# One block for five stages, each opening interleaved with the last steps of the stage in front

**Profiler page.** One profiled execution on the slowest core, in us unless ns is written; L12 is line 12 of the kernel. 1 busy time (PEld: TensorE's weight loads), 2 busy tenths in 40 slices (PEclk: granted clock), 3 DMA queues, 4 the chain that ended last, 5 costly groups with the idle time before them and its releaser, 6 DMA issues. The chain is left out here.

```text
span 848.5 us, 14412 instructions
## 1 busy us (share of the span) xinstructions
PE 731.6 (86%) x4116; PEld 463.1 (55%) x4116; DVE 523.1 (62%) x1672; ACT 512.7 (60%) x1328; POOL 217.2 (26%) x405
## 2 busy tenths in 40 slices
PE   0629895897799999999589999999599399999997
PEld 0218784896566666666345545553489345544553
DVE  3578995487577777876435555542598445555542
ACT  0515552475588888888256666666377266666664
POOL 0062445100234444343301221200531311111100
PEclk9976867599699999999779999999699699999999
DMA  9600000000000000000000000000000000000000
GB/s 266 126 0 1 0 0 1 1 1 2 1 1 1 0 0 0 0 0 1 2 0 1 2 1 0 0 1 1 0 2 0 1 0 8 7 7 6 7 6 13
DMA packets 2115, 9.85 MB, mean 12 GB/s; under 512 B 276, under 2 KB 1432, under 8 KB 1560
## 3 DMA queue, kind: packets, MB, share of 16 engines
q1 hardware_dynamic: 2072, 9.34, 4.2%
HBM read 8.29 MB, written 1.05 MB: 11 GB/s over the span
## 5 line engine op out<-in xcount | busy, mean ns | idle before, releaser
L1237 ACT ACTIVATE ff_h<-psum,par 128x512 f32<-128x512 f32 x256 | 174.4, 687 | 106.7 <-PE psum L1161 104.9
L1171 PE MATMUL psum<-ff_h,par 128*64 128x512 f32 x512 | 139.6, 624 | 0.1
L962 ACT ACTIVATE l_pr<-psum,l_nm 128x256 f32<-128x256 f32 x256 | 118.2, 481 | 14.5 <-DVE l_nm L993 14.3
L1160 PE MATMUL psum<-xh,w_hl 128*128 128x512 f32 x256 | 115.8, 452 | 0.0
L1161 PE MATMUL psum<-xl,w_hl 128*128 128x512 f32 x256 | 102.8, 402 | 0.0
L990 DVE TENSOR_REDUCE l_sm<-psum 128x4 f32<-128x1024 f32 x64 | 78.4, 1224 | 22.6 <-PE psum L875 21.5
L1331 DVE TENSOR_TENSOR ff_part<-psum,ff_yb 128x512 f32<-128x512 f32 x48 | 33.2, 692 | 93.8 <-ACT ff_yb L1228 93.6
L1160 PEld LDWEIGHTS psum<-xh,w_hl 128*128 128x128 f32 x256 | 49.4, 193 | 71.8 <-ACT ff_h L1237 66.5
L596 POOL TENSOR_TENSOR rstd<-ve,neg_half 128x4 f32<-128x4 f32 (+1 forms) x40 | 35.5, 886 | 207.5 <-DVE ve L591 207.5
L875 PE MATMUL psum<-l_kk,l_qq 64*128 64x256 f32 x512 | 74.8, 413 | 1.9 <-ACT l_pr L962 1.4
L888 PE MATMUL psum<-l_pr,l_wz 128*64 128x256 f32 x512 | 69.3, 392 | 1.3 <-POOL l_wz L1051 1.3
(11 more groups left out here) (204 smaller groups left out, 1481.2 us busy)
## 6 DMA issues: line engine op xcount, KB each, us to landing
w_raw<-weights SPq DMA_DIRECT2D x2, 1508.0 KB, 26.3
xf<-x_feat SPq DMA_DIRECT2D x2, 1024.0 KB, 9.6
par<-small SPq DMA_DIRECT2D x1, 1312.0 KB
T<-x_tok SPq DMA_DIRECT2D x1, 1024.0 KB, 15.7
out<-T SPq DMA_DIRECT2D x8, 128.0 KB, 1.8
con<-consts SPq DMA_DIRECT2D x1, 499.5 KB
w_raw<-weights SPq DMA_DIRECT2D x2, 96.0 KB
vm<-vmem SPq DMA_DIRECT2D x1, 2.0 KB
```

The source lines that it names most:

```text
L962: last = nc.scalar.activation(pr[c][:, u, :], unit(c % 2, u), ACT.Exp, bias=nm[c][:, u:u + 1], scale=SCALE, accum_out=z[c][:, u:u + 1])
L1160: nc.tensor.matmul(HP[i % 2], w, xh[p][:, :], start=True, stop=False)
L1171: nc.tensor.matmul(Y[g % 2][u * C:(u + 1) * C, :], w2[:, b * C:(b + 1) * C], f["h"][(2 * m + u) % 4][:, :], start=(m % HB == 0), stop=(m % ...
L1237: nc.scalar.activation(f["h"][j % 4][:, :], HP[j % 2], ACT.Gelu, bias=b1[:, block_of(j):block_of(j) + 1]).then_inc(s_["gelu"], 1)
```

**Timings so far.**

| | us |
|---|---|
| time before, median of 3 runs (lowest to highest) | 850.85 (849.14 to 852.48) |
| the profiled execution, its own time | 850.31 |
| its span | 848.5 |
| PE busy in the span | 731.6 (86%) |
| DVE busy | 523.1 (62%) |
| ACT busy | 512.7 (60%) |
| POOL busy | 217.2 (26%) |
| granted TensorE clock, mean over the span | 0.912 |

**Task.**

```python
x = x + _L0_conv_ref(_gn(x), ...)                # linear attention, 4 heads of 32, on a group norm
x = _L1_conv_ref(x, ...)                         # one softmax attention of 256 x 256 per image, times gamma
t = _to_tokens(x)                                # 16 x 256 tokens x 64
t = t + _L2_attn_ref(_ln_t(t), ...)              # 8 query heads of 64, one key and value head
t = t + _L2_ffn_ref(_ln_t(t), ...)               # 8 experts 64 -> 256 -> 64, all computed, top 2 weighted
t = t + _L3_attn_ref(_ln_t(t), ...)              # one head of 64
t = t + _L3_ffn_ref(_ln_t(t), ...)               # 8 experts again
x = _from_tokens(t, x)
```

**Change tried.**

- The five calls return generators, one per engine and stage, that yield at named points (a step, or a part of one); one block walks through them, so that an engine's program for the opening of a stage is put between the last steps of the stage in front. The unrolled first and last steps are interleaved; the loops in the middle are as they were.
- The barriers between the five stages go. In their place the norms wait for the pair, image or chunk of T that they read (`ready`), and TensorE waits, at points of its program, for the last readers of PSUM banks that the next stage takes over.
- In the second use of a stage's semaphores a wait for zero or less becomes a wait for the count at which the first use ended.
- L1, L2 and the feed-forward stages each have norm buffers and operand tiles of their own (L3 takes L1's); the raw weights and L0's operands are freed after the first phase. Banks are renumbered in both small attentions (V and O swap halves of theirs), and in L2 the banks of Q and X are swapped.

The work of every stage, its instructions and their shapes are otherwise the same.

```diff
+def walk(eng, peel, stop, total, step):
+
+    for s in range(peel):
+        yield from step(s, s % 2)
+    with eng.Fori(peel, stop - 1, 2) as s:
+        for u in range(2):
+            for _ in step(s + u, (peel + u) % 2):
+                pass
+    for s in range(stop, total):
+        yield from step(s, s % 2)
+
+
+def until(program, mark):
+
+    for m in program:
+        if m == mark:
+            return
+    raise ValueError(mark)
+
+
+def finish(program):
+    for _ in program:
+        pass
...
+        bank = [psum[:, i, :] for i in range(8)]
+        att, fwd = attention_buffers(sb, sem), feed_forward_buffers(sb, sem)
+        sa, ff = att["s"], fwd["s"]
+        half = B // 2
+
+        def known(n, last):
+            return n if isinstance(n, int) else last
+
+        def after_l1(dve, b):
+            dve.wait_ge(sa["t"], known(b, B - 1) // 2 + 1)
+
+        def after_l2(dve, c):
+            dve.wait_ge(sk["t"], 2 * known(c, NC - 1) + 2)
+
+        def after_f2(dve, s):
+            dve.wait_ge(ff["t"], known(s, NC - 1) + 1)
+
+        def after_l3(dve, c):
+            dve.wait_ge(sa["t"], half + known(c, NC - 1) + 1)
+
+        l1 = phase_small_attention(nc, "l1", att, (bank[6], bank[7], bank[0], bank[1:3], bank[3:5], bank[5]), T, W, ident,
+                                   neg_half, False, zero1[:, 0:1], zero1[:, 0:1], None, prm("gamma"),
+                                   float(L1_D) ** -0.5, 0, None)
+        l2, sk, cs, qs = phase_l2_attention(nc, sb, sem, psum, T, W, ident, neg_half, zero1, prm("wo"), after_l1)
+        f2 = phase_ffn(nc, "f2", fwd, psum, T, W, prm, ident, cst, sel, neg_half, euler, None, out_done, 0, after_l2)
+        l3 = phase_small_attention(nc, "l3", att, (bank[6], bank[0], bank[1], bank[2:4], bank[4:6], bank[7]), T, W, ident,
+                                   neg_half, True, prm("bq"), prm("bk"), prm("bv"), None,
+                                   float(D3) ** -0.5, 1, after_f2)
+        f3 = phase_ffn(nc, "f3", fwd, psum, T, W, prm, ident, cst, sel, neg_half, euler, out, out_done, 1, after_l3)
+
+        with nc.Block() as block:
+            @block.tensor
+            def _(pe):
+                a, k, f, b, g = (x.tensor(pe) for x in (l1, l2, f2, l3, f3))
+                until(a, half)
+                pe.wait_ge(sa["lo"], half)
+                until(k, (0, 0))
+                until(a, (half + 1, "s"))
+                pe.wait_ge(sa["qklo"], half)
+                until(k, (0, 2))
+                until(a, (half + 2, "pt"))
+                pe.wait_ge(sa["exp"], half)
+                until(k, (0, 3))
+                finish(a)
+                pe.wait_ge(sa["ptc"], half)
+                pe.wait_ge(sa["t"], half)
+                pe.wait_ge(sa["vc"], half)
+
+                until(k, (B, 0))
+                pe.wait_ge(sk["kc"], B)
+                pe.wait_ge(sk["v2c"], B)
+                until(f, "x")
+                until(k, (B, 2))
+                until(f, "lg")
+                until(k, (B + 1, 1))
+                pe.wait_ge(cs["exp"][2], B)
+                until(f, (0, 1))
+                until(k, (B + 1, 2))
+                until(f, (0, 2))
+                finish(k)
+                pe.wait_ge(cs["exp"][3], B)
+                pe.wait_ge(sk["gc"], B)
+                pe.wait_ge(qs["qc"][1], B)
+                pe.wait_ge(sk["t"], B)
+
+                until(f, (NC - 1, 12))
+                pe.wait_ge(ff["wtc"], NC)
+                until(b, 0)
+                until(f, (NC, 1))
+                pe.wait_ge(ff["gelu"], NB * NC)
+                until(b, (1, "xt"))
+                finish(f)
+                pe.wait_ge(ff["t"], NC)
+                until(b, 1)
+                pe.wait_ge(ff["part"], EP * NC)
+                pe.wait_ge(ff["yb"], EP * NC)
+
+                until(b, half)
+                pe.wait_ge(sa["lo"], 2 * half)
+                until(g, "x")
+                until(b, (half + 1, "s"))
+                until(g, "lg")
+                until(b, (half + 2, "pt"))
+                pe.wait_ge(sa["qklo"], 2 * half)
+                until(g, (0, 1))
+                finish(b)
+                pe.wait_ge(sa["exp"], 2 * half)
+                pe.wait_ge(sa["ptc"], 2 * half)
+                pe.wait_ge(sa["t"], 2 * half)
+                finish(g)
+
+            @block.scalar
+            def _(act):
+                a, k, f, b, g = (x.scalar(act) for x in (l1, l2, f2, l3, f3))
+                until(a, half)
+                until(k, (0, 0))
+                until(a, half + 1)
+                until(k, (0, 2))
+                finish(a)
+                until(k, (B, 0))
+                until(f, "hi")
+                until(k, (B + 1, 1))
+                until(f, (0, 0))
+                finish(k)
+                until(f, (NC - 1, 13))
+                until(b, 0)
+                finish(f)
+                until(b, half)
+                until(g, "hi")
+                finish(b)
+                finish(g)
+
+            @block.vector
+            def _(dve):
+                a, k, f, b, g = (x.vector(dve) for x in (l1, l2, f2, l3, f3))
+                until(a, (half, "max"))
+                until(k, "norm")
+                until(a, (half + 1, "max"))
+                until(k, (0, 1))
+                until(a, half + 1)
+                until(k, (0, 2))
+                finish(a)
+                until(k, (B - 1, 2))
+                until(f, "norm0")
+                until(k, (B - 1, 3))
+                until(f, "norm1")
+                until(k, (B, 1))
+                until(f, "lo")
+                until(k, (B, 3))
+                until(f, "chosen")
+                until(k, (B + 1, 0))
+                until(f, "gates")
+                finish(k)
+                until(f, (NC - 1, 1))
+                until(b, "norm")
+                until(f, (NC - 1, 2))
+                until(b, 0)
+                until(f, (NC, 0))
+                until(b, (1, "qk"))
+                finish(f)
+                until(b, half - 2)
+                until(g, "norm0")
+                until(b, half - 1)
+                until(g, "norm1")
+                until(b, (half + 1, "max"))
+                until(g, "lo")
+                until(b, half + 1)
+                until(g, "gates")
+                finish(b)
+                finish(g)
+
+            @block.gpsimd
+            def _(pool):
+                a, k, f, b, g = (x.gpsimd(pool) for x in (l1, l2, f2, l3, f3))
+                finish(a)
+                until(k, (B - 1, 2))
+                until(f, "norm0")
+                until(k, (B - 1, 3))
+                until(f, "norm1")
+                until(k, (B, 3))
+                until(f, "gap")
+                finish(k)
+                finish(f)
+                finish(b)
+                finish(g)
+
+            @block.sync
+            def _(sp):
+                f3.sync(sp)
...
@@ phase_small_attention, and the same in phase_ffn
-        if not (isinstance(value, int) and value <= 0):
-            eng.wait_ge(s_[name], value + before * per_step.get(name, 1))
...
+        if isinstance(value, int) and value <= 0:
+            if not before:
+                return
+            value = 0
+        eng.wait_ge(s_[name], value + before * per_step.get(name, 1))
...
@@ phase_l2_attention
-    OUT, Q, X = bank[5], bank[6], bank[7]
+    OUT, X, Q = bank[5], bank[6], bank[7]
```

More of the change, by code:

```diff
@@ L99, in steps @@
         step(s, s % 2)
+def walk(eng, peel, stop, total, step):
[15 more added lines that the diff above has]
+        pass
+@dataclass
+class Phase:
+    tensor: Callable
+    scalar: Callable
+    vector: Callable
+    gpsimd: Callable
+    sync: Callable = None
 class Scope:
@@ L191, in sem @@
         return sems[-1]
+    w_raw = sb("w_raw", [P, WCOLS])
+    xh = [sb(f"l0_xh{p}", [P, N], F32R) for p in range(2)]
+    xl = [sb(f"l0_xl{p}", [P, N], F32R) for p in range(2)]
     xf = sb("xf", [P, B, N])
@@ new lines, in scalar, with step @@
+    def scalar(act):
+        def step(s, p):
+            q = 1 - p
+            if live(s - 3, PAIRS):
+                wait(act, "pt", s - 2)
+                wait(act, "o", s - 3)
+                for u in range(2):
+                    last = nc.scalar.copy(pts[:, u, :, :].rearrange("p t n -> p (t n)"), PT[u])
+                last.then_inc(s_["ptc"], 1)
+            if live(s - 1, PAIRS):
+                wait(act, "qk", s)
+                wait(act, "s", 2 * (s - 2))
+                nc.scalar.activation(qh[q][:, :], Q, ACT.Identity, bias=bq)
+                nc.scalar.activation(kh[q][:, :], K, ACT.Identity, bias=bk).then_inc(s_["qkhi"], 1)
+            if live(s, PAIRS):
+                wait(act, "xt", s + 1)
+                wait(act, "v", s - 1)
+                nc.scalar.copy(xh[p][:, :], XT).then_inc(s_["hi"], 1)
+            if live(s - 2, PAIRS):
+                wait(act, "pt", s - 3)
+                wait(act, "rz", s - 3)
+                for u in range(2):
```

(218 more changed lines are left out.)

1089 lines of the change are left out of this document (435 added, 654 removed).

**Estimate beforehand.** TensorE was taken to set the pace. Of a 66 us ceiling (48 idle at stage changes, 18 clock) two thirds was counted, about 32 us idle plus 12 us clock, 44 together, giving 807 us, range 792 to 824.

**After the run.** The kernel now needs 1.5% less time.

The changed kernel took 838.16 us (median of 4 runs, 835.46 to 840.16), beside 850.12 us (849.14 to 852.48) for the kernel before: a ratio of 0.9853, with a 95% interval of 0.9817 to 0.9890. It is 12 us faster, where 44 were forecast; its time lies outside the forecast range. The profiled execution took 835.46 us.

The account below looks back on a forecast made before the run.

Parts of the forecast that it names:

- if the gaps stay short, the grant should stay up: At the four changes of stage: shorter TensorE gaps should keep the clock up; full clock takes about 18 us less.
- the clock term: TensorE work at half clock around the four changes of stage: about 18 us to gain at full clock, 12 counted.
- two thirds of 48 us: TensorE stands still 48 us in all at the four changes of stage; about 32 us of it was counted as removable.
- one late wait holds up both stages: Each engine runs its merged program in order; a reason given for counting only two thirds of the 66 us.
- the other engines had room: At the changes of stage the other engines are busy a third to two thirds, leaving room for the next opening.
- two thirds of a ceiling of 66 us: Ceiling of 48 us idle time plus 18 us clock at the changes of stage; 44 us of it was counted.
- The case named for a loss: Handovers: last steps wait on the next stage, clock drops, added waits exceed removed idle; 863 us, slower chance 0.02.
- TensorE is busy for nearly all of every slice outside the changes of stage: Whole kernel: TensorE sets the pace and stands still only at the changes of stage, 48 us in all.

**Why the prediction was wrong.**

The forecast was 807 us, 44 less: 32 us of TensorE's idle time at the four handovers, and 12 us from a clock that would no longer drop. Measured were 12 us less (850.12 to 838.16). F2 below is the feed-forward behind L2, F3 the one behind L3. The direction and the place were right, the size was not.

**The main cause: the clock did not stay up.** This is the step that failed: "if the gaps stay short, the grant should stay up". The gaps became shorter, and the grant fell all the same, for 17 to 21 us in each of three of the four handovers, behind waits of TensorE of 1 to 5 us. Matmul work of the handovers done at a granted clock of about 0.5 (1.2 GHz) grew from 38.7 to 51.5 us, since the interleaving had put the front stage's last steps where the clock was down; the same 16 matmuls took 1.98 us ahead of such a fall and 3.51 us behind it. TensorE's busy time in the handovers rose by 5.0 us (237.6 to 242.6) where 12 less were counted on, 17 of the 32 us missing. With 75 matmuls of no use put into the waits of three handovers (and one more wait of TensorE with them), their clocks were 0.98 to 1.00 and the kernel took 818.99 us: 19 us less than the changed kernel, and 33 less than the 851.89 us of before beside it. The kernel's own matmuls in the four handovers then took 222.6 us instead of 242.6, and the rest of the handovers' time stayed (34.6 us beside 32.8). Against the 237.6 us before the change that is 15 us, where 12 were counted on. So the clock term was real and about as large as forecast, but the change as made did not collect it.

The Trainium skill ("TensorE: Matmul & The Clock Gate", section "HAM oscillation — how this bites in real kernels") ties such losses to idle gaps of TensorE between bursts of matmuls, each burst then starting at the lower clock; in its example the gaps are DMA waits of about 3 to 5 us. The traces agree in part: half clock follows idle stretches, and filling them with matmuls kept it away. But here a wait of 1.89 us was followed by half clock, and the burst behind it started at full clock, at 199.1 us, with the fall at 200.1. Where page and trace differ, the measurement decides.

**The idle time was the second miss.** Forecast: two thirds of 48 us. Measured: from 50.1 to 32.8 us in the four handovers, cut at the same instructions in both traces: 17 us, so the other 15 us missing. The prediction had named the reason ("one late wait holds up both stages") and priced it too low. At F2 to L3 TensorE waited 4.9 us for L3's first tile, because VectorE's first norm of L3 stood behind an F2 operation for which VectorE idled for 3.82 us; moving that norm ahead, and nothing else, made the handover 7.5 us shorter (50.9 to 43.4). The kernel took 829.46 us, 8.7 less; of that, 2.2 us in the trace lie at L1 to L2, which the move does not touch. At L2 to F2 the removed waits of 5.8 and 3.5 us were replaced by 7.4 us of waits on L2's last weights, which on GpSimd stood among F2's first norms and behind F2's choice of experts. Moving the choice behind them cut these waits to 3.5 us, but brought 2.2 us on the gate weights.

**That the other engines had room** was right as an average (GpSimd had more than was said: in the windows around the four changes it was busy for 17 to 40% of the time, not a third to two thirds) and was not enough: what counted was where in its program an engine with room met the work.

**The forecast gave the barriers themselves no price**, and that held: one block without barriers but with the stages in sequence took 854.04 us beside 851.89 (ratio 1.0016, 0.9998 to 1.0034). All of the measured gain is the interleaving's.

**That two thirds of a ceiling of 66 us could be had** was too much by 8 us even for a kernel that looks after both terms: with 57 matmuls in the waits, the norm moved ahead and the choice of experts moved back, the handovers were 35.9 us shorter than before, where 44 were forecast, and the kernel took 815.20 us (851.47 for the kernel before beside it).

**The case named for a loss**, the clock dropping as before and new waits longer than the removed ones, came true in its first half: the clock dropped, but the idle time still shrank by 17 us. That TensorE is busy for nearly all of every slice outside the changes of stage leaves out the start of the span (0, 6 and 2 tenths in its first three slices); no term of the sum used it.

What stays open: which waits let the clock fall and which do not, how the 19 us would divide if the waits were closed by useful work instead, and how much of the L1 to L2 and L3 to F3 waits a better order can remove. In the sequential form 159 of the added matmuls changed nothing (852.30 us beside 854.04) since they overran their waits; 112 of them gave 846.60 us. So the clock's worth without interleaving is at least 7 us there. With the 112 matmuls TensorE's own work in the handovers took about 20 us less (242.3 to 222.4), which is the estimate of the most that matmuls that fit could give.

**What to carry to other kernels.**

Closing a gap between stages is worth its idle time at once, but the clock only if what is left of the gap no longer lets it fall: the handover from L1 to L2, with waits of 1 to 2 us on TensorE, still ran at half clock for 20 us, and then denser interleaving puts more work into the slow stretch. So price the clock for each handover by itself, with a chance that it does not come back, and look at TensorE's work at half clock, not at the time at half clock. When in-order programs are merged, check for each inserted piece what its engine waits for just ahead of it: work that is ready should stand before a wait, not behind it; and matmuls put in to hold the clock must end before the wait does.

**What the runs showed of the hardware that was not expected.**

- A short wait can be enough, and need not be. At L1 to L2 of the changed kernel the clock fell at 200.1 us after one idle stretch of 1.89 us (197.2 to 199.1), and again at 217.1 after one of 1.06 us. But at L2 to F2 of the same kernel waits of 1.37 and 1.56 us (from 394.2 and 398.3) left it at full until 411.7, and with the 75 added matmuls a wait of 1.87 us (from 211.8) at L1 to L2 brought no fall in the whole handover.
- A longer wait did not cost more clock. Behind the two longest waits of the changed kernel's first three handovers (4.4 and 4.9 us) the clock was at half for 3.4 us each, behind waits of 1.9 us for 13.7 us; these runs don't settle what decides it.
- In some kernels the clock goes with the spread between runs. The four runs of the changed kernel had spans of 833.7, 835.6, 837.1 and 838.4 us, and mean granted clocks of 0.923, 0.921, 0.917 and 0.915, in the same order. The ten runs of the sequential form show no such order: the fastest, 851.42 us, had 0.908, and the slowest, 855.14, had 0.911.
- The added matmuls don't cost what they save: 75 of them, each with a span of about 0.39 us and starting some 0.23 us apart in a row (18 in 4.26 us), came with a kernel that is 19 us faster.
